# An eight-core transformer kernel: the last head pair of the sixteen-head attention summed by GpSimd and VectorE with an ending of its own, and unread products and the output bias rearranged in the single-head attention

### What is the reference?

```python
def _L1_xattn_ref(q, kv, Wq, Wk, Wv, Wo, bo):     # 16 heads, HEAD_DIM 64
    qh = (q @ Wq).reshape(B, N, 16, 64).transpose(0, 2, 1, 3)
    kh = (kv @ Wk).reshape(B, M, 16, 64).transpose(0, 2, 1, 3)
    vh = (kv @ Wv).reshape(B, M, 16, 64).transpose(0, 2, 1, 3)
    scores = jnp.einsum('bhnd,bhmd->bhnm', qh, kh) * scale
    attn = jax.nn.softmax(scores, axis=-1)
    out = jnp.einsum('bhnm,bhmd->bhnd', attn, vh)
    return out.transpose(0, 2, 1, 3).reshape(B, N, 1024) @ Wo + bo
def _L1_ffn_ref(x, w1, conv_w, conv_b, w2):
    h = bit_linear(x, w1)                         # act_quant and weight_quant inside
    h = depthwise_conv1d(h.transpose(0, 2, 1), conv_w, conv_b)
    return bit_linear(jax.nn.silu(h.transpose(0, 2, 1)), w2)
def _L2_xattn_ref(query, key, value, Wq, bq, Wk, bk, Wv, bv):   # one head, no scale
    q, k, v = query @ Wq + bq, key @ Wk + bk, value @ Wv + bv
    return jax.nn.softmax(q @ k.T, axis=-1) @ v   # einsum per batch item
...
x = x + _L1_xattn_ref(_layernorm(x), ctx_512, ctx_512, ...)
x = x + _L1_ffn_ref(_layernorm(x), ...)
x = x + _L2_xattn_ref(_layernorm(x), ctx_512, ctx_512, ...)
```

### Which lines change?

In the sixteen-head attention GpSimd adds only chunks 0 to 2 of the last pair; VectorE adds chunks 3 and 4, joins the two sums, adds chunks 5 and 6 and folds the two halves (TS). The last pair's denominators (TN) and output products (TO) use other PSUM banks, so that neither waits for the other's reader; TO is four products of 128 columns, in two banks. In the single-head attention one unread product stands before every M (before: before every second), three instead of two before F, two instead of three before Q2, and the bias products (now XM) move from behind Q1 to the front. In the convolution stage there are 8 unread products in place of 7, and ScalarE's warm-up Silu comes two instructions earlier.

```diff
--- before.py
+++ after.py
@@ -890,7 +890,7 @@
         LEAD = 8
-        PAUSE = {"F": 2, "Q1": 1, "Q2": 3}
+        PAUSE = {"F": 3, "Q1": 1, "Q2": 2}
         timed = []
         for s in range(total):
             base = KT * s
@@ -908,9 +908,9 @@
             timed += [(base + KT - 0.4, dict(kind="A", **f)), (base + KT + 1.9, dict(kind="C", **f)),
                       (base + KT + 7.6, dict(kind="N", **f)), (base + KT + 8.9, dict(kind="ND", **f))]
         timed += [(KT * total + 11, dict(kind="O", **f)), (KT * total + 12, dict(kind="OD", **f))]
-        timed.append((-LEAD, dict(kind="X")))
+        timed += [(-LEAD - 0.2, dict(kind="XM")), (-LEAD, dict(kind="X"))]
...
-        incs = {"X": {}, "S": dict(qk=1, ex=1), "PV": dict(pv=1), "M": dict(mm=1, mr=1), "MF": dict(nm=1),
+        incs = {"XM": {}, "X": {}, "S": dict(qk=1, ex=1), "PV": dict(pv=1), "M": dict(mm=1, mr=1), "MF": dict(nm=1),
...
@@ -930,8 +930,14 @@
             def emit(op):
                 k = op["kind"]
+                if k == "XM":
+                    for q in range(QT):
+                        r = nc.tensor.matmul(ps_x[:, q * D:(q + 1) * D], g.ones[0:1, :], bo[:, :], start=True, stop=True)
+                    r.then_inc(bo_mm, 1)
                 if k in PAUSE or k == "M":
-                    fill_pause(nc, g, ps_s[0], PAUSE.get(k, 2 if op.get("first") else (op["count"]["mm"] + 1) % 2))
+                    fill_pause(nc, g, ps_s[0], PAUSE.get(k, 2 if op.get("first") else 1))
                 if k == "S":
                     t, n = op["t"], rows(op["t"])
                     if t == 0:
@@ -1009,12 +1015,6 @@
                     r.then_inc(mj, 1)
                     if k == "F":
                         norm.turn(pe, ps_o)
-                    if k == "Q1":
-                        for q in range(QT):
-                            r = nc.tensor.matmul(ps_x[:, q * D:(q + 1) * D], g.ones[0:1, :], bo[:, :], start=True, stop=True)
-                        r.then_inc(bo_mm, 1)
             plan.run(emit)
@@ -1203,6 +1203,7 @@
         qk, ex, pv, mm, mr, nm = sem("scores"), sem("exped"), sem("pv"), sem("maxmm"), sem("maxed"), sem("negmax")
         mj, mf, qc = sem("side"), sem("side_free"), sem("q_cast")
         ac, xs, sp_ = sem("acc_out"), sem("x_added"), sem("summed")
+        tail_sum, tail_inverted, tail_added = sem("tail_sum"), sem("tail_inverted"), sem("tail_added")
         sized_up, means_done, tern = sem("sized_up"), sem("means_done"), [sem(f"ternary{k}") for k in range(2)]
@@ -1221,14 +1222,22 @@
             after = [6.6] * 4 + ([12.6] * 3 if s < G - 1 else [10.55, 10.55, 12.6])
             for k in range(NCH):
                 timed += [(base + 2 * k - 2, dict(kind="S", chunk=k, queries=q2, **f)), (base + after[k], dict(kind="PV", chunk=k, **f))]
-            timed += [(base + KT - 0.35, dict(kind="A", **f)), (base + KT + 3.2, dict(kind="N", **f)), (base + KT + 11.2, dict(kind="O", **f))]
+            timed.append((base + KT - 0.35, dict(kind="A", **f)))
+            if s < G - 1:
+                timed += [(base + KT + 3.2, dict(kind="N", **f)), (base + KT + 11.2, dict(kind="O", **f))]
+            else:
+                timed += [(base + after, dict(kind="TS", step=i, **f)) for i, after in enumerate((6.7, 6.8, 10.6, 10.65, 10.7))]
+                timed += [(base + KT + 1, dict(kind="TN", **f)), (base + KT + 2, dict(kind="TO", **f))]
...
-                "N": dict(mj=1, mf=1), "O": dict(mj=1, mf=1, xs=QT * HG)}
+                "N": dict(mj=1, mf=1), "O": dict(mj=1, mf=1, xs=QT * HG),
+                "TS": {}, "TN": dict(mj=1), "TO": dict(mj=1)}
         plan = Plan(timed, incs, dict(qk=0, ex=SB, pv=PB, mm=0, mr=MB, nm=0, mj=0, mf=1, qc=0, ac=0, xs=0))
         sides = {(op["kind"], op["s"]): op for op in plan.steps if op["kind"] in ("N", "O")}
@@ -1298,6 +1307,27 @@
                                      g.ctx_a[:, k0:k0 + n], start=True, stop=True).then_inc(mm, 1)
                     if op["s"] == 0:
                         keep_busy()
+                elif k == "TN":
+                    pe.wait_ge(tail_sum, 5)
+                    pe.wait_ge(mr, at(op, "mr"))
+                    for q in range(QT):
+                        for j in range(HG):
+                            c0 = j * S + q * P
+                            r = nc.tensor.matmul(ps_m[0][:, q * HG + j:q * HG + j + 1], total[:, op["par"], c0:c0 + P], g.ones[:, 0:1], start=True, stop=True)
+                    r.then_inc(mj, 1)
+                elif k == "TO":
+                    pe.wait_ge(mf, at(op, "mf"))
+                    pe.wait_ge(ac, op["s"] + 1)
+                    for j in range(HG):
+                        part = slice(DC * j, DC * j + DC)
+                        for q in range(QT):
+                            r = nc.tensor.matmul((ps_w, ps_m[1])[j][:, q * D:(q + 1) * D], acc[part, op["par"], q * P:(q + 1) * P],
+                                                 wvo[part, op["s"], j, :], start=True, stop=True)
+                    r.then_inc(mj, 1)
                 elif k in ("Q1", "Q2", "N", "O", "WM"):
                     pe.wait_ge(mf, at(op, "mf", 1))
@@ -1483,13 +1513,60 @@
                     dve.wait_ge(xs, (op["s"] + 1) * QT * HG)
                     dve.sem_inc(mf, 1)
+                elif k == "TS":
+                    i, m0 = op["step"], (G - 1) * NCH
+                    mine, other = sum_w[:, op["par"], :], sum_w[:, 1 - op["par"], :]
+                    chunk = lambda c: prob[:, (m0 + c) % PB, :]
+                    if i:
+                        dve.wait_ge(tail_sum, i)
+                    if i == 0:
+                        dve.wait_ge(ex, SB + m0 + 5)
+                        dve.wait_ge(sp_, (G - 1) * SUMS)
+                        r = nc.vector.tensor_tensor(other, chunk(3), chunk(4), ALU.add)
+                    elif i == 1:
+                        dve.wait_ge(sp_, (G - 1) * SUMS + 2)
+                        r = nc.vector.tensor_tensor(mine, mine, other, ALU.add)
+                    elif i == 2:
+                        dve.wait_ge(ex, SB + m0 + 6)
+                        r = nc.vector.tensor_tensor(mine, mine, chunk(5), ALU.add)
+                    elif i == 3:
+                        dve.wait_ge(ex, SB + m0 + 7)
+                        r = nc.vector.tensor_tensor(mine[0:LAST, 0:N], mine[0:LAST, 0:N], chunk(6)[0:LAST, 0:N], ALU.add)
+                    else:
+                        r = nc.vector.tensor_tensor(total[:, op["par"], :], mine[:, 0:N], mine[:, N:2 * N], ALU.add)
+                    r.then_inc(tail_sum, 1)
+                elif k == "TN":
+                    dve.wait_ge(mj, at(op, "mj"))
+                    nc.vector.reciprocal(rec[:, op["par"], :, :].rearrange("p q j -> p (q j)"), ps_m[0][:, 0:QT * HG]).then_inc(tail_inverted, 1)
+                elif k == "TO":
+                    dve.wait_ge(mj, at(op, "mj"))
+                    dve.wait_ge(tail_inverted, 1)
+                    dve.wait_ge(xs, op["s"] * QT * HG)
+                    for j in range(HG):
+                        for q in range(QT):
+                            if j:
+                                dve.wait_ge(tail_added, q + 1)
+                            nc.vector.scalar_tensor_tensor(g.x[:, q, :], (ps_w, ps_m[1])[j][:, q * D:(q + 1) * D],
+                                                           rec[:, op["par"], q, j:j + 1], g.x[:, q, :],
+                                                           ALU.mult, ALU.add).then_inc(tail_added, 1)
             plan.run(emit)
         @block.gpsimd
         def _(pool):
             def emit(op):
-                if op["kind"] == "PV" and op["chunk"] > 0:
+                if op["kind"] == "PV" and 0 < op["chunk"] < (NCH if op["s"] < G - 1 else 3):
                     m, par, done = op["count"]["pv"] - PB - 1, op["par"], op["s"] * SUMS
                     dst = sum_w[:, par, :]
@@ -1904,7 +1981,7 @@
         @block.tensor
         def _(pe):
-            fill_pause(nc, g, ps_u, 7)
+            fill_pause(nc, g, ps_u, 8)
             pe.wait_ge(identb_done, 1)
             pe.wait_ge(zi_done, 1)
@@ -1949,11 +2026,11 @@
         def _(act):
             act.wait_ge(moments_done, NT)
             nc.scalar.activation(g.std[:, :], g.mv[:, :, 1], ACT.Sqrt, bias=g.cols[:, 0:1]).then_inc(std_done, 1)
+            nc.scalar.activation(warm[:, :], g.ones[:, 0:1], ACT.Silu)
             act.wait_ge(quant_step, 4)
             for q in range(QT):
                 nc.scalar.activation(diag[:, q, :], g.ident[:, :], ACT.Copy, scale=inv[:, q:q + 1]).then_inc(diag_done, 1)
-            nc.scalar.activation(warm[:, :], g.ones[:, 0:1], ACT.Silu)
             act.wait_ge(turned, 1)
             nc.scalar.activation(xiT[:, :], ps_t[:, 0:S], ACT.Copy).then_inc(xiT_done, 1)
```

### What does the profiler show before the change?

How to read it: one execution, slowest core, us unless ns; L and a number is a source line. 1 busy time by engine, 2 the same in 40 slices (tenths; PEclk the granted TensorE clock), 3 DMA queues, 4 the chain that set the end, 5 groups by cost and what they waited for, 6 DMA issues and landing times. The chain is left out here.

```text
span 542.4 us, 10439 instructions; the slowest of 8 cores (537.1 to 542.4 us)
## 1 busy us (share of the span) xinstructions
PE 473.4 (87%) x4004; PEld 271.0 (50%) x4004; DVE 329.6 (61%) x734; ACT 309.5 (57%) x497; POOL 311.4 (57%) x239
## 2 busy tenths in 40 slices
PE   7789999869878999999998958896978999998585
PEld 5445554528323555555554546543654555545363
DVE  4698878159658465656564237424646888881473
ACT  5777898733513454545444415335657778997553
POOL 4899688317001877787778820030447997893034
PEclk8999999955569999999999968556979999999699
DMA  6200032050010000000000000001010000321000
GB/s 140 92 2 3 22 86 75 8 123 1 0 40 0 1 1 1 1 0 2 1 0 2 1 12 1 1 1 44 1 46 17 2 3 27 99 79 34 2 1 10
DMA packets 10108, 13.34 MB, mean 25 GB/s; under 512 B 3382, under 2 KB 5569, under 8 KB 9931
## 3 DMA queue, kind: packets, MB, share of 16 engines
q1 hardware_dynamic: 9899, 12.27, 8.5%
q10 hardware_dynamic: 160, 0.41, 0.3%
HBM read 12.54 MB, written 0.13 MB: 23 GB/s over the span
## 5 line engine op out<-in xcount | busy, mean ns | idle before, releaser
L750 DVE TENSOR_REDUCE a_mx<-a_ps_m 128x1 f32<-128x512 f32 x192 | 122.6, 685 | 27.9 <-PE a_ps_m L509 27.0
L637 ACT ACTIVATE a_prob<-a_ps_s 128x1024 f32<-128x1024 f32 (+1 forms) x112 | 105.2, 959 | 24.3 <-PE a_ps_s L466 20.6
L1428 DVE TENSOR_REDUCE a_mx<-a_ps_m 128x1 f32<-128x400 f32 (+1 forms) x128 | 68.9, 570 | 41.2 <-PE a_ps_m L1297 39.9
L1364 ACT ACTIVATE a_prob<-a_ps_s 128x1024 f32<-128x1024 f32 (+1 forms) x56 | 53.5, 960 | 51.7 <-PE a_ps_s L1274 51.5
L1502 POOL TENSOR_TENSOR a_sum_w<-a_sum_w,a_prob 128x1024 f32<-128x1024 f32 x32 | 75.3, 2352 | 8.7 <-ACT a_prob L1364 4.9
L509 PE MATMUL a_ps_m<-a_k,a_q 128*128 128x512 f16 (+1 forms) x256 | 70.2, 338 | 1.4 <-DVE a_mx L750 1.4
L466 PE MATMUL a_ps_s<-a_q,a_k 128*128 128x512 f16 (+1 forms) x208 | 63.2, 381 | 1.2 <-ACT a_q L669 0.7
L486 PE MATMUL a_ps_o<-a_prob,a_v 128*9 128x128 f32 (+1 forms) x1664 | 54.5, 273 | 0.0
L486 PEld LDWEIGHTS a_ps_o<-a_prob,a_v 128*9 128x9 f32 (+1 forms) x1664 | 40.7, 90 | 16.6 <-issue 16.2
L1286 PE MATMUL a_ps_o<-a_prob,ctx_v 128*64 128x256 f32 (+1 forms) x416 | 48.7, 383 | 0.0
L1498 POOL TENSOR_TENSOR a_sum_w<-a_prob 128x1024 f32<-128x1024 f32 x8 | 18.8, 2346 | 49.1 <-ACT a_prob L1364 49.1
(11 more groups left out here) (386 smaller groups left out, 823.8 us busy)
## 6 DMA issues: line engine op xcount, KB each, us to landing
a_raw_w<-in_f_wg SPq DMA_DIRECT2D x7, 256.0 KB, 5.0
a_raw_w<-in_f_wu SPq DMA_DIRECT2D x7, 256.0 KB, 3.1
a_raw_w<-in_f_wd SPq DMA_DIRECT2D x7, 256.0 KB, 3.1
weights<-in_f_we SPq DMA_DIRECT2D x1, 512.0 KB
weights<-in_a_wq SPq DMA_DIRECT2D x1, 512.0 KB, 4.9
weights<-in_a_wo SPq DMA_DIRECT2D x1, 512.0 KB, 8.0
weights<-in_f_w SPq DMA_DIRECT2D x2, 256.0 KB, 2.9
ctx_v<-in_ctxV SPq DMA_DIRECT2D x1, 416.0 KB, 5.7
```

Of the source, the lines that this page charges most:

```text
L637: nc.scalar.activation(prob[0:n, m % PB, 0:width], op["slot"][0:n, 0:width], ACT.Exp).then_inc(ex, 1)
L750: nc.vector.reduce_max(mx[:, op["par"], op["j"], op["piece"]:op["piece"] + 1], bank[:, 0:n], AX.X).then_inc(mr, 1)
L1364: nc.scalar.activation(prob[0:n, m % PB, 0:width], ps_s[m % SB][0:n, 0:width], ACT.Exp).then_inc(ex, 1)
L1428: nc.vector.reduce_max(mx[:, op["q"], op["j"], op["piece"]:op["piece"] + 1], ps_m[(op["count"]["mm"] - 1) % MB][:, 0:n], AX.X).then_inc(mr, 1)
```

### How fast was the old version?

| what | value |
|---|---|
| median of 3 runs | 543.54 us |
| the profiled execution's own time | 544.23 us |
| its span on the slowest core (core 1) | 542.4 us |
| spans of the 8 cores | 538.9, 542.4, 537.1, 538.2, 542.0, 540.1, 538.2, 539.4 us |
| busy shares on core 1 | PE 87%, DVE 61%, ACT 57%, POOL 57% |
| granted TensorE clock, mean on core 1 | 0.886 |
| core 1: last GpSimd chain of the sixteen-head attention ends | 315.51 us |
| core 1: convolution stage, first to last instruction | 321.6 to 340.2 us |
| core 1: single-head attention, first to last instruction | 341.1 to 370.1 us |

### Faster or slower?

The kernel now needs 0.81% less time.

The changed kernel runs at 539.29 us (median of 4 runs, 538.1 to 539.74), the kernel before in the same job at 543.62 us: a ratio of 0.9919, 95% interval 0.9902 to 0.9936, or 0.81% less (4.3 us by the medians). One of the four runs before was slow (594.44 us); all ratios here compare fast runs. The result is inside the predicted range and 2.9 us above the predicted 536.4.

The account below looks back on a forecast made before the run. The stages run one after another, so a cut at one stage's end was taken as a cut of the whole. The sum was 543.5 - 5.9 - 0.2 - 1.0 = 536.4 us, range 532.5 to 540.

Parts of the forecast that it names:

- The ending: Last pair of the sixteen-head attention: with VectorE summing, the last adds end near 315 us, not 320.79; 5.9 us less.
- The convolution stage: Convolution stage: the table load leaves a place where it delayed one copy by some tenths; 0.2 us less.
- The bias products: Single-head attention: moving them is neutral, as they delay the folding by what they no longer take behind Q1.
- The unread products between the score pieces: M phase, single-head attention: three more products, about 0.5 us each at the low clock, some hidden behind VectorE's maxima; 0.7 lost.
- The clock: Single-head attention: if denser TensorE work lifts the clock earlier, scores and PV gain 2 to 4 us on the slowest core.
- the single-head stage: Single-head attention as a whole, called open: a net gain of 1.0 us was put in.

### Why was the prediction right in total and wrong for the single-head attention?

The measured 539.29 us against 543.62 has one main cause and one counterweight. The main cause is that VectorE, not GpSimd, finishes the last pair's sums. The counterweight is an unread product between every two score pieces (M) of the single-head attention, the eight products between the queries (Q1) and the negated maxima (Q2).

- **The ending, forecast as 5.9 us less.** From the last exponential to the last add into x it was 11.93 us and is 5.36 us now, 6.6 us less. The total comes 4.35 us earlier (2.30 in place of 6.65 us behind the last exponential). The rest is 2.2 us shorter, because TensorE still has its high clock (1.05 us for the denominators' products in place of 1.62) and the output products are four half-height ones in two banks: the adds start 0.78 us behind the first of them, where 1.05 was reckoned and 2.11 passed before. The denominators' products are missing from the forecast's sum, but they run beside VectorE's adds of the pair before, so this cost nothing. With the single-head attention as before, the kernel ran at 0.9868 of the kernel before with VectorE's sums, and at 0.9985 (interval to 1.0004) with GpSimd's and only the banks and shapes of the ending new: the sums carry the gain. The step was right and 0.7 us too small; the next stage starts 6.3 us earlier and not 6.6, as the last exponential itself comes 0.4 us later on core 7 than on core 1 before.
- **The convolution stage, forecast as 0.2 us less.** It lost 0.5 us on six cores and 0.1 on the slowest. Right in sign and of no weight; no run shows whether the warm-up's new place or the eighth unread product did it.
- **The bias products, forecast as neutral.** Neutral they are, but not for the reason given. Both the description of the change and the prediction put them at the front, ahead of the folding. They are planned at -8.2, behind the last M, and run between it and Q2 (L937 in the changed kernel). They take 1.15 us there and no longer 1.16 us behind Q1; with them put back alone the kernel ran at 0.9934 of the kernel before, against 0.9919, which the intervals do not tell apart.
- **The unread products between the score pieces, forecast as 0.7 us lost: this step failed.** The prediction counted three more products at about 0.5 us, in part hidden behind VectorE's maxima. It didn't see that two M of 64 rows each run side by side (0.52 us for two, 0.51 for one) as long as nothing stands between them. With one in between, eight M take 8.17 us from first to last start in place of 4.69: 3.5 us lost at the low clock, and nothing hidden. The size reckoned for a product holds where it stands ahead of a pair: a pair with one takes 1.17 us and with two 1.60, so the second costs 0.43. Between the two of a pair it costs 1.17. By these rows about 1.3 of the 3.5 us are the three products' own and 2.2 the broken pairs (an estimate). With only the rule that places these products as before, and so six of them in place of nine, the kernel ran at 0.9855 of the kernel before (interval 0.9808 to 0.9901), 3.5 us better than the changed kernel by the two ratios; with the same nine products placed ahead of pairs, at 0.9792.
- **The clock, forecast to rise earlier on the slowest core for 2 to 4 us: this missed too.** It rose ahead of the score pieces and stayed on two of eight cores (single-head stage 24.2 us), rose briefly on one, and stayed at 1.2 GHz on five until 357 to 360 us (31.6 to 31.8 us). The slowest core is the metric, so the two gain nothing. On the slowest core the high clock came 8.2 us behind the first score product, and 11.7 before; from that product to the stage's end this core is 1.1 us shorter, not 2 to 4. Where the pairs were kept, with two unread products ahead of each and three ahead of the first, all eight cores rose early and the stage took 23.5 to 23.7 us. That was seen by core in the profiled execution; the four times of that kernel lie within 1.1 us. Why is not settled. On three of the cores the clock rose before the first score piece, so not because of the pairs; on the other five it rose among the pieces, and both the pairs and the third product ahead of them, which closes a pause of TensorE, were new there. The runs show what order of work preceded the rise, not what makes the clock rise.

Net, the single-head stage was forecast 1.0 us shorter and came out 2.06 us longer on the slowest core: 0.12 us ahead of the queries' products, 3.04 from them to the first score product, and 1.10 less behind it. With that edit undone whole, the rest of the change ran at 537.22 us, 0.9868 of the kernel before; the forecast without its 1.0 us for this stage is 537.4. That the total fell inside the range is in part luck. The single-head stage missed by 3.1 us, and what made up for some of it was an ending 0.4 us better by the start of the next stage than forecast (6.26 against 5.9) and 0.85 us behind the single-head stage that the forecast did not have and no run explains.

### What carries over to other kernels?

Before placing filler products, look which neighbours share the array: a filler that fills all rows, put between two products of half the rows, costs not only its own time but the overlap as well (here 1.17 us where it costs 0.43 in front of a pair that already has one). Put it in front of the pair. An ending without a successor deserves its own division of work: sums that are free on a slow engine in the middle of a stage are the critical path at its end. And on eight cores count how many cores get the faster clock, not whether one does.

### What did the runs show of the hardware that was not expected?

- VectorE's add of 128 x 1024 float32 from SBUF took 1.22 to 1.23 us alone and 2.50 us when it started at 304.29 while GpSimd's add ran (303.35 to 305.72); GpSimd's took 2.37 us, its add before that one 2.34. From 305.72 to VectorE's end at 306.79 are 1.07 us, nearly a whole add: by these times VectorE got next to nothing done until GpSimd was through. All eight cores of the changed kernel have this add at 2.50 to 2.51 us. The Trainium skill, page "SBUF — State Buffer", section "Terms", calls the port pair that the two share exclusive and held for the full instruction; these rows agree with it.
- At the low clock the way from the queries' products to the first score product was the same to 0.03 us in every kernel with the same schedule (10.96 to 10.98 with the old schedule, 14.01 to 14.04 with a product between every two M, on cores that stayed at the low clock). The spread between cores in this stage goes with when the clock rises: in the kernel before 18.0 us behind the stage's start on core 6, whose stage took 26.7 us, and 25.9 behind it on core 1, whose stage took 29.8.
- The high clock can be granted on some cores and not on others that run the same instructions: core 1 of the changed kernel had 1.0 from 340 to 343 us and 0.5 from 344 on, core 2 had 1.0 from 340 to 357.
